# Two stacked sign convolutions on eight cores: loads in whole pairs, bands split by layer, sums of opposite sign

## Chip, cores and metric

The kernel runs on the 8 cores of one Trainium2 chip, each with 32 of the 256 channels. The metric is the device time in microseconds of the slowest core.

## The reference, cut to what matters

```python
def _conv_ref(x, kernel):            # both layers, depthwise 3x3, padding SAME
    return conv(sign(x), sign(kernel))   # sign is +1 at x >= 0, else -1

def _gn(v, G=32, eps=1e-5):          # groups of 8 channels, over one image
    m = jnp.mean(g, axis=(1, 2, 4), keepdims=True)
    s = jnp.var(g, axis=(1, 2, 4), keepdims=True)
    return ((g - m) / jnp.sqrt(s + eps)).reshape(v.shape)

x = x + _conv_ref(_gn(x), L0_kernel)     # x: 16 x 112 x 112 x 256, float32
x = x + _conv_ref(_gn(x), L1_kernel)
```

Only the sign of the normalised value is used, so each layer compares its input with the mean of its group of 8 channels over the image.

## The kernel before

A core's work is 64 items (one image, one group of 8 channels), taken as 32 pairs of images; rows lie on the 112 partitions. ScalarE sums an image (line 327) and a convolution's output (line 339), GpSimd joins the sums (line 291), and TensorE turns them into means by a matmul with a constant matrix (line 478). VectorE and GpSimd make the signs. TensorE convolves with banded weights (line 496), three matmuls a channel, and both layers add up in the same PSUM slot; VectorE adds the result to the input in place (line 438), and SyncE stores it. The bands are built at the start: taps are placed in rows, the rows are stored in HBM, and they are read back shifted by one element a partition (line 198). At the start SyncE's queue holds the first six items as single loads, with the bands between the second and the third of them.

Of the kernel before, what the change touches and what calls it, by code (L numbers as in the profile page):

```python
# [24 lines left out]
ALU = mybir.AluOpType  # L25
# [7 lines left out]
NCORES = 8  # L33
# [10 lines left out]
GROUP_ROWS = GROUP * LAYERS  # L44
GROUP_BANDS = GROUP_ROWS * BAND_ROW
# [9 lines left out]
SINGLE_PAIRS = 3  # L55
SINGLE = SINGLE_PAIRS * PAIR
# [9 lines left out]
WARM_UP = (50, 14, 4)  # L66
# [3 lines left out]
CONSTANTS = 9  # L70
FIRST_FILLS = 2
# [9 lines left out]
def sign_conv_kernel(nc, x, k, out):  # L81
    band_rows = nc.dram_tensor("band_rows", [COPIES, GROUPS, ROW_W], BYTE, kind="Internal").ap()

    with ExitStack() as ctx:
# [6 lines left out]
        pairs = sb("pairs", [H, BUFFERS, PAIR, GROUP, W], F32)  # L91
# [5 lines left out]
        minus_means0 = sb("minus_means0", [H, SLOTS, PAIR], F32)  # L97
# [3 lines left out]
        averager = sb("averager", [H, H], F32)  # L101
        idle = sb("idle", [H, M], BF16)
        probe = sb("probe", [H, 1], BF16)
        row_taps = sb("row_taps", [COPIES, GROUPS, GROUP_ROWS, TAPS, TAPS], F32)
        rows = sb("rows", [COPIES, ROW_W], FP8)
        taps = sb("taps", [GROUPS * GROUP_ROWS, TAPS, TAPS], F32)
        tap_sums = sb("tap_sums", [GROUPS * GROUP_ROWS, 3, TAPS], F32)
        sum_rows = sb("sum_rows", [GROUPS * GROUP_ROWS, BAND_ROW + 1], FP8)
# [13 lines left out]
        rows_stored = sem("rows_stored")  # L122
        bands_loaded = [sem(f"bands_loaded{g}") for g in range(GROUPS)]
        first_loaded = [sem(f"first_loaded{i}") for i in range(SINGLE)]
# [8 lines left out]
        minus_means_ready = sem("minus_means_ready")  # L133
# [12 lines left out]
        def item(i):  # L146
            return pairs[:, i // PAIR % BUFFERS, i % PAIR, :, :]
# [15 lines left out]
        def mean1_of(i):  # L163
            return means[:, i // PAIR % SLOTS, i % PAIR:i % PAIR + 1]
# [5 lines left out]
        def minus_mean0(i):  # L170
            return minus_means0[:, i // PAIR % SLOTS, i % PAIR:i % PAIR + 1]
# [15 lines left out]
        def place_taps(g):  # L187

            row = rows[:, M:M + GROUP_BANDS].rearrange("r (c d t) -> r c d t", d=TAPS, t=PITCH)
            for dy in range(TAPS):  # L190
                nc.vector.tensor_scalar(row[:, :, :, TAPS - 1 - dy], row_taps[:, g, :, dy, :],
                                        -4.0, None, ALU.mult, saturate=False).then_inc(taps_placed, 1)

        def load_bands(queue, g, parts):

            for h in range(parts.start * COPIES, parts.stop * COPIES, COPIES):
                src = bass.AP(band_rows.tensor, g * ROW_W + M + 1 - h, [[GROUPS * ROW_W - 1, COPIES], [1, REGION - 1]])
                queue.dma_start(bands[h:h + COPIES, g % BAND_RING, 0:REGION - 1].bitcast(BYTE), src
                                ).then_inc(bands_loaded[g], DMA)

        def load_sums(queue, g):
            queue.dma_start(bands[H:H + 1, g % BAND_RING, 0:GROUP_BANDS].bitcast(BYTE).rearrange("p (c t) -> p c t", c=GROUP_ROWS),
                            sum_rows[g * GROUP_ROWS:(g + 1) * GROUP_ROWS, 0:BAND_ROW].bitcast(BYTE)
                            ).then_inc(bands_loaded[g], DMA)
# [4 lines left out]
        def _(sp):  # L209
            def load_item(i):  # L210
                sp.dma_start(item(i), x[i // PAIR, :, i % PAIR, :, :]).then_inc(first_loaded[i], DMA)  # L211

# [6 lines left out]
            def store(p, channels):  # L219
                sp.dma_start(out[p, :, :, channels, :], pair(p)[:, :, channels, :]).then_inc(stored[p % BUFFERS], DMA)  # L220

            def store_rows(g):
# [3 lines left out]
            sp.dma_start(row_taps[:, :, :, :, :].rearrange("r g c a b -> r (g c a b)"),  # L226
                         bass.AP(k.tensor, 0, [[0, COPIES], [1, GROUPS * GROUP_ROWS * TAPS * TAPS]])
                         ).then_inc(row_taps_loaded, DMA)
# [12 lines left out]
            for p in range(PAIRS):  # L241
                if halved(p):
                    for half in range(HALVES):
                        sp.wait_ge(added, HALVES * p + half + 1)
                        store(p, channels_of(half))
                else:
                    sp.wait_ge(added, HALVES * (p + 1))
                    store(p, slice(0, GROUP))
                if p + FETCHED < PAIRS:
                    load(p + FETCHED)  # L250
                g = p // GROUP_PAIRS + 1
                if g < GROUPS and p % GROUP_PAIRS == STORE_ROWS_PAIR:
                    store_rows(g)
                if g < GROUPS and p % GROUP_PAIRS == LOAD_BANDS_PAIR:
                    sp.wait_ge(rows_stored, DMA * (g + 1))
                    if g >= BAND_RING:

                        sp.wait_ge(conv1_ready, HALVES * GROUP_PAIRS * (g - 1))
                    load_bands(sp, g, slice(0, H // COPIES))
                    load_sums(sp, g)  # L260
# [4 lines left out]
        def _(pool):  # L265
            fills = [(averager[:, :], 1.0 / (H * W * GROUP)),
# [19 lines left out]
            def total(p):  # L286
                pool.wait_ge(conv_sum_ready, PAIR * (p + 1))
                if p >= SUMS:
# [3 lines left out]
                                        ALU.subtract).then_inc(totals_ready, 1)  # L292

            total(0)
            for p in range(PAIRS - 1):
                if p + SLOTS < PAIRS:
                    even, odd = (p + SLOTS) * PAIR, (p + SLOTS) * PAIR + 1
                    pool.wait_ge(minus_means_ready, p + 1)
# [13 lines left out]
        def _(act):  # L312
            def sum_image(i):
                p = i // PAIR
                if i < SINGLE:
                    act.wait_ge(first_loaded[i], DMA)
                elif i % PAIR == 0:

                    whole = sum(q % BUFFERS == p % BUFFERS for q in range(SINGLE_PAIRS, p + 1))
                    act.wait_ge(loaded[p % BUFFERS], whole * DMA)  # L320
# [6 lines left out]
                nc.scalar.activation(unread[0][:, i % RING, :, :], item(i), ACT.Copy,  # L327
# [14 lines left out]
            def compare(i):  # L342
                p = i // PAIR - SLOTS
                act.wait_ge(minus_means_ready, p + 1)
# [5 lines left out]
            act.dma_start(taps[:, :, :], k.rearrange("c l a b -> (c l) a b")).then_inc(taps_loaded, DMA)  # L350
# [22 lines left out]
        def _(dve):  # L373
# [3 lines left out]
            nc.vector.memset(signs[0][96:H + 1, 0, :, :, :].bitcast(F32), twice(0xBF80)).then_inc(first_ones_set, 1)  # L377
            dve.wait_ge(row_taps_loaded, DMA)
            nc.vector.tensor_scalar(row_taps[:, 0, :, :, :], row_taps[:, 0, :, :, :], 0.0, 0.5, ALU.is_ge, ALU.subtract
# [3 lines left out]
            place_taps(0)  # L383

            dve.wait_ge(taps_loaded, DMA)
# [10 lines left out]
            nc.vector.tensor_scalar(sums, whole.unsqueeze(2).broadcast_to([GROUPS * GROUP_ROWS, TAPS, PITCH]),  # L396
# [6 lines left out]
            nc.vector.tensor_scalar(row_taps[:, 1:, :, :, :], row_taps[:, 1:, :, :, :], 0.0, 0.5, ALU.is_ge, ALU.subtract  # L403
                                    ).then_inc(row_taps_signed, 1)
            dve.wait_ge(constants_set, CONSTANTS)
# [17 lines left out]
            def bit1(p, half):  # L423
# [4 lines left out]
                for i in range(p * PAIR, (p + 1) * PAIR):  # L428
                    nc.vector.scalar_tensor_tensor(sign_of(1, i, channels), slot_of(i)[:, channels, :], mean1_of(i),  # L429
                                                   item(i)[:, channels, :], ALU.add, ALU.is_le).then_inc(sign1_ready, 1)  # L430

            def add(p, half):
# [3 lines left out]
                where = pair(p)[:, :, channels, :]  # L436
                taken = slots[0:H, p % SLOTS, channels, 0:PAIR * W].rearrange("h c (j w) -> h j c w", j=PAIR)
# [18 lines left out]
        def _(pe):  # L456
# [7 lines left out]
            def bring_own_mean0(i):  # L464
                pe.wait_ge(image_sum_ready, i + 1)
                nc.tensor.matmul(own_mean0(i), averager[:, :], image_sum(i),  # L466
# [14 lines left out]
            def conv(layer, p, half):  # L481
# [5 lines left out]
                else:  # L487
                    pe.wait_ge(sign0_ready, (p - SLOTS + 1) * PAIR)

                    pe.wait_ge(added, HALVES * (p - SLOTS) + half + 1)  # L490
                if layer == 0 and p % GROUP_PAIRS == 0 and half == 0:
                    pe.wait_ge(bands_loaded[g], (H // COPIES + 1) * DMA)
                for c in range(half * HALF, (half + 1) * HALF):
                    for dx in range(TAPS):
                        at = ((c * LAYERS + layer) * TAPS + dx) * PITCH
# [12 lines left out]
            pe.wait_ge(constants_set, CONSTANTS)  # L508
# [8 lines left out]
            conv(0, 1, 0)  # L517
            bring_means(0)
            conv(0, 1, 1)
# [10 lines left out]
def build_program():  # L530
    nc = bass.Bass("TRN2", target_bir_lowering=False)
    x = nc.dram_tensor("x", [PAIRS, H, PAIR, GROUP, W], F32, kind="ExternalInput").ap()
    k = nc.dram_tensor("k", [CC, LAYERS, TAPS, TAPS], F32, kind="ExternalInput").ap()
    out = nc.dram_tensor("out", [PAIRS, H, PAIR, GROUP, W], F32, kind="ExternalOutput").ap()
# [16 lines left out]
```

## Time and profile before

| what | value |
|---|---|
| time, median of 3 runs | 213.82 us (213.54 to 214.16) |
| profiled execution, its own time | 213.78 us |
| its span, slowest core (core 2) | 212.2 us |
| spans of the other cores | 207.1 to 211.9 us |
| busy PE, DVE, ACT, POOL | 177.5, 161.4, 151.4, 97.1 us |
| window 0 to 10 us: PE busy, DMA share | 5.43 us, 0.41 |
| window 10 to 20 us: PE busy, DMA share, granted clock | 6.46 us, 0.94, 0.55 |
| window 120 to 160 us: PE busy, DMA share, granted clock | 37.35 us, 0.99, 1.00 |
| item 0's load issued, its sum begins | 1.58 us, 5.87 us |
| item 1's load issued, its sum begins | 5.08 us, 10.36 us |
| 28 to 190 us, DVE waits for conv results (line 438) | 18.6 us in 31 waits |
| 28 to 190 us, ACT waits for loads | 1.0 us in 1 wait |

PE is TensorE, DVE is VectorE, ACT is ScalarE, POOL is GpSimd; a name with q is that engine's queue of issues. Busy times are sums over the execution, and the windows count from the span's start.

### The profile page before, as it was taken

What the parts mean: (1) busy time and instruction counts of PE and PEld (TensorE: products, weight loads), DVE (VectorE), ACT (ScalarE), POOL (GpSimd) and SP (SyncE); (2) the same over time, 40 slices, a digit from 0 to 9 for tenths busy, and PEclk for the clock granted to TensorE, in tenths of its full rate; (3) what the DMA queues carried; (4) which work ended last, traced back from release to release, by engine and by line L of the source; (5) the groups of instructions that cost most, each with busy time, mean ns of one, the idle gap of its engine ahead of it and who ended that gap; (6) DMA issues with size and microseconds to landing.
All of it is one profiled execution on the core that took longest, in us unless ns stands there. A gap on an engine that the chain in (4) does not pass through costs nothing.

```text
span 212.2 us, 5338 instructions; the slowest of 8 cores (207.1 to 212.2 us)
## 1 busy us (share of the span) xinstructions
PE 177.5 (84%) x1676; PEld 163.6 (77%) x1676; DVE 161.4 (76%) x282; ACT 151.4 (71%) x288; POOL 97.1 (46%) x135
## 2 busy tenths in 40 slices
PE   7438678699999999989999999999998998999770
PEld 7326567588888888888899888888888888888650
DVE  6312458558888888888888888889988888888861
ACT  2216598788888888888888888888888889454300
POOL 2500324516555555555555555555555555454000
PEclk9857979799999999999999999999999999999968
DMA  3499999979999999999999999999999944344445
GB/s 88 113 226 274 231 238 259 358 246 284 279 242 363 363 330 304 278 336 279 280 361 346 300 304 281 297 331 272 316 337 333 325 161 145 122 136 151 154 151 151
DMA packets 10045, 54.87 MB, mean 259 GB/s; under 512 B 1590, under 2 KB 2038, under 8 KB 10018
## 3 DMA queue, kind: packets, MB, share of 16 engines
q1 hardware_dynamic: 9854, 54.23, 83.7%
q10 hardware_dynamic: 164, 0.31, 0.5%
q8 instruction: 14, 0.23, 0.5%
q14 instruction: 13, 0.11, 0.1%
HBM read 28.19 MB, written 26.31 MB: 257 GB/s over the span
## 4 chain that ended last, share of the span: by engine, by line
PE 44%; ACT 18%; issue 18%; DMA 6%; POOL 5%; DVE 3%; ACTq 2%; SPq 2%; POOLq 0%; DVEq 0%
PE slots L496 40%; ACT unread L339 16%; DMA pairs<-x 6%; PE slots L478 5%; POOL pair_sums L291 3%; POOL signs L279 2%; ACT unread L327 2%; DVE pairs L438 1%; SPq L211 1%; ACT compared L348 1%; DVE rows L376 1%; ACTq L338 0%; DVE signs L377 0%; ACTq L326 0%; DVE signs L429 0%
## 5 line engine op out<-in xcount | busy, mean ns | idle before, releaser
L496 PE MATMUL slots<-signs,bands 113*128 113x224 bf16 x1536 | 161.3, 265 | 7.2 <-DMA bands<-sum_rows 3.3
L496 PEld LDWEIGHTS slots<-signs,bands 113*128 113x128 fp8e4 x1536 | 148.2, 100 | 13.0 <-issue 8.7
L438 DVE TENSOR_TENSOR pairs<-pairs,slots 112x896 f32<-112x896 f32 x64 | 69.6, 1087 | 23.8 <-PE slots L496 21.6
L429 DVE SCALAR_TENSOR_TENSOR signs<-slots,means,pairs 112x448 bf16<-112x448 f32 x128 | 78.8, 680 | 3.9 <-DVE means L417 0.7
L339 ACT ACTIVATE unread<-slots 112x896 bf16<-112x896 f32 x64 | 58.1, 912 | 26.3 <-PE slots L496 26.3
L327 ACT ACTIVATE unread<-pairs 112x896 bf16<-112x896 f32 x64 | 60.1, 946 | 15.8 <-DMA pairs<-x 15.8
L302 POOL TENSOR_SCALAR steep<-pairs,minus_means 112x896 bf16<-112x896 f32 x30 | 30.4, 1015 | 45.1 <-DVE minus_means L418 45.1
L348 ACT ACTIVATE compared<-pairs,minus_means 112x896 bf16<-112x896 f32 x30 | 31.1, 1036 | 4.2 <-DVE minus_means L418 3.8
L283 POOL TENSOR_SCALAR signs<-compared 112x896 bf16<-112x896 bf16 x30 | 28.6, 954 | 4.5 <-ACT compared L348 4.5
L283 POOL TENSOR_SCALAR signs<-steep 112x896 bf16<-112x896 bf16 x30 | 28.4, 948 | 4.7 <-POOL steep L302 4.7
L478 PEld LDWEIGHTS slots<-pair_sums,averager 112*112 112x112 f32 x64 | 8.7, 174 | 24.3 <-issue 24.3
L291 POOL TENSOR_TENSOR pair_sums<-pair_sums,conv_sums 112x2 f32<-112x2 f32 x32 | 6.3, 196 | 43.9 <-ACT unread L339 43.9
L478 PE MATMUL slots<-pair_sums,averager 112*112 112x4 f32 (+1 forms) x64 | 10.5, 235 | 17.0 <-POOL pair_sums L291 15.0
L339 ACT ACTIVATION_READ_ACCUMULATOR unread<-slots 112x1 f32 x64 | 12.7, 198 | 0.0
L327 ACT ACTIVATION_READ_ACCUMULATOR unread<-pairs 112x1 f32 x64 | 12.5, 196 | 0.0
L410 DVE TENSOR_SCALAR signs<-pairs,slots 112x896 bf16<-112x896 f32 x4 | 2.7, 692 | 11.7 <-PE slots L466 11.7
L417 DVE COPY means<-slots 112x4 f32<-112x4 f32 x30 | 4.7, 158 | 4.9 <-PE slots L478 4.6
L461 PE MATMUL slots<-idle 112*128 112x128 bf16 x68 | 7.0, 292 | 1.4 <-DVE idle L375 1.4
L461 PEld LDWEIGHTS slots<-idle 112*128 112x128 bf16 x68 | 6.7, 140 | 1.4 <-issue 1.4
L466 PE MATMUL slots<-pair_sums,averager 112*112 112x1 f32 x8 | 1.6, 269 | 3.5 <-POOL signs L279 3.2
L466 PEld LDWEIGHTS slots<-pair_sums,averager 112*112 112x112 f32 x8 | 1.4, 230 | 3.9 <-issue 3.9
L418 DVE TENSOR_SCALAR minus_means<-slots 112x2 f32<-112x2 f32 x30 | 4.4, 148 | 0.0
(23 smaller groups left out, 14.0 us busy)
## 6 DMA issues: line engine op xcount, KB each, us to landing
out<-pairs SPq DMA_DIRECT2D x31, 784.0 KB, 6.3
pairs<-x SPq DMA_DIRECT2D x29, 784.0 KB, 9.4
pairs<-x SPq DMA_DIRECT2D x6, 392.0 KB, 6.6
bands<-band_rows SPq DMA_DIRECT2D x14, 148.7 KB
out<-pairs SPq DMA_DIRECT2D x2, 392.0 KB, 3.4
band_rows<-rows SPq DMA_DIRECT2D x4, 152.2 KB
bands<-band_rows ACTq DMA_DIRECT2D x2, 148.7 KB
bands<-sum_rows SPq DMA_DIRECT2D x4, 5.3 KB
```

Source lines behind the costliest of these rows:

```text
L283: nc.gpsimd.tensor_scalar(sign_of(0, i, slice(0, GROUP)), (compared if i % PAIR else steep)[:, :, :], 0.0, -1.0, ALU.min, ALU.max).then_in ...
L291: nc.gpsimd.tensor_tensor(pair_sums[:, p % SUMS, 0:PAIR], image_sums(p), conv_sums[:, p % SUMS, :], ALU.subtract).then_inc(totals_ready, 1)
L302: nc.gpsimd.tensor_scalar(steep[:, :, :], item(even), minus_mean0(even), STEEP, ALU.add, ALU.mult).then_inc(steep_ready, 1)
L327: nc.scalar.activation(unread[0][:, i % RING, :, :], item(i), ACT.Copy, accum_out=image_sum(i)).then_inc(image_sum_ready, 1)
L339: nc.scalar.activation(unread[1][:, i % RING, :, :], slot_of(i), ACT.Copy, accum_out=conv_sums[:, p % SUMS, i % PAIR:i % PAIR + 1]).then_i ...
L348: nc.scalar.activation(compared[:, :, :], item(i), ACT.Sign, bias=minus_mean0(i)).then_inc(compared_ready, 1)
L417: nc.vector.tensor_copy(means[:, p % SLOTS, :], carried).then_inc(means_taken, 1)
L429: nc.vector.scalar_tensor_tensor(sign_of(1, i, channels), slot_of(i)[:, channels, :], mean1_of(i), item(i)[:, channels, :], ALU.add, ALU.i ...
L438: nc.vector.tensor_tensor(where, where, taken, ALU.subtract).then_inc(added, 1)
L461: nc.tensor.matmul(slots[:, SLOTS - 1, GROUP - 1, 0:M], idle[:, :], idle[:, :], start=True, stop=True, skip_group_check=True)
L478: nc.tensor.matmul(where, averager[:, :], what, start=False, stop=True, skip_group_check=True).then_inc(means_ready, 1)
L496: last = nc.tensor.matmul(slots[:, p % SLOTS, c, 0:PAIR * W], bands[:, g % BAND_RING, at:at + M], signs[layer][:, p % RING, c, :, dx:dx + ...
```

## The change

Six things are changed together. The first items are no longer loaded one by one but in pairs, two pairs ahead of the bands. In HBM's arrays and in the buffers the two images lie side by side within a channel. The bands of a group are ordered layer by layer; layer 0's go out on ScalarE's ring and layer 1's on SyncE's, each with a semaphore of its own. The bands wait for three of the constant fills, the first means for two, the first convolution for all ten. Sums and means are kept negative, so that one copy brings what a copy and a multiplication brought. The first `bring_means` stands behind both halves of the convolution of pair 1, and the warm-up matmuls are 56, 10 and 4.

```diff
-            load_item(0)
+            load(0)
             store_rows(0)
-            load_item(1)
-            sp.wait_ge(constants_set, CONSTANTS)
-            sp.wait_ge(rows_stored, DMA)
-            load_bands(sp, 0, slice(0, 2))
+            load(1)
             sp.wait_ge(sum_rows_ready, 3)
             load_sums(sp, 0)
-            for i in range(PAIR, SINGLE):
-                load_item(i)
-            for p in range(SINGLE_PAIRS, FETCHED):
+            sp.wait_ge(constants_set, GAPS)
+            sp.wait_ge(rows_stored, DMA)
+            load_bands(sp, 0, FIRST_BANDS, REGION - 1, layer1_loaded)
+            for p in range(2, FETCHED):
                 load(p)
...
-            fills = [(averager[:, :], 1.0 / (H * W * GROUP)),
+            mean = 1.0 / (H * W * GROUP)
+            fills = [(averager[:, :], mean), (minus_averager[:, :], -mean),
                      (bands[96:H + 1, :, GROUP_BANDS:].bitcast(F32), 0.0),
...
-            pool.wait_ge(first_ones_set, 1)
             for count, (where, value) in enumerate(fills):
                 if count == FIRST_FILLS:
                     pool.wait_ge(taps_placed, TAPS)
+                    pool.wait_ge(first_ones_set, 1)
...
-                nc.scalar.activation(unread[0][:, i % RING, :, :], item(i), ACT.Copy,
+                nc.scalar.activation(unread[0][:, i % RING, :, :], item(i), ACT.Copy, scale=-1.0,
                                      accum_out=image_sum(i)).then_inc(image_sum_ready, 1)
...
             sum_image(0)
-            act.wait_ge(constants_set, CONSTANTS)
+            act.wait_ge(constants_set, GAPS)
             act.wait_ge(rows_stored, DMA)
-            load_bands(act, 0, slice(2, 4))
+            load_bands(act, 0, 0, FIRST_BANDS, bands_loaded[0])
...
             nc.vector.memset(rows[:, :].bitcast(U32), 0).then_inc(rows_cleared, 1)
-            nc.vector.memset(signs[0][96:H + 1, 0, :, :, :].bitcast(F32), twice(0xBF80)).then_inc(first_ones_set, 1)
...
             place_taps(0)
+            nc.vector.memset(signs[0][96:H + 1, 0, :, :, :].bitcast(F32), twice(0xBF80)).then_inc(first_ones_set, 1)
...
-                    carried = means1_and_carried(p)
-                    nc.vector.tensor_copy(means[:, p % SLOTS, :], carried).then_inc(means_taken, 1)
-                    nc.vector.tensor_scalar(minus_means0[:, p % SLOTS, :], carried[:, PAIR:], -1.0, None, ALU.mult
-                                            ).then_inc(minus_means_ready, 1)
+                    nc.vector.tensor_copy(means[:, p % SLOTS, :], means1_and_carried(p)).then_inc(means_taken, 1)
...
-                where = pair(p)[:, :, channels, :]
-                taken = slots[0:H, p % SLOTS, channels, 0:PAIR * W].rearrange("h c (j w) -> h j c w", j=PAIR)
+                where = pair(p)[:, channels, :, :]
+                taken = slots[0:H, p % SLOTS, channels, 0:PAIR * W].rearrange("h c (j w) -> h c j w", j=PAIR)
...
+                if p == 0 and half == 0:
+                    pe.wait_ge(constants_set, CONSTANTS)
+                    if layer == 1:
+                        pe.wait_ge(layer1_loaded, H // COPIES * DMA)
                 if layer == 0 and p % GROUP_PAIRS == 0 and half == 0:
-                    pe.wait_ge(bands_loaded[g], (H // COPIES + 1) * DMA)
+                    pe.wait_ge(bands_loaded[g], (H // COPIES + LAYERS) * DMA)
...
-            pe.wait_ge(constants_set, CONSTANTS)
+            pe.wait_ge(constants_set, AVERAGERS)
             bring_own_mean0(0)
...
             conv(0, 1, 0)
+            conv(0, 1, 1)
             bring_means(0)
-            conv(0, 1, 1)
```

## Rows read from the trace of the kernel before

**Rows 1.** Timeline, start: start us, duration us, engine, line, operation, tiles, count, idle before.

```profile
4.79 4.33 POOL L279 MEMSET signs<- 17x912 f32 x7
...
9.26 1.01 ACTq L198 DMA_DIRECT2D bands<-band_rows  x2
...
15.77 4.01 PE L496 MATMUL slots<-signs,bands 113*128 113x224 bf16 x24 [3.28 <-DMA bands<-sum_rows]
...
25.94 0.95 ACT L327 ACTIVATE unread<-pairs 112x896 bf16<-112x896 f32 x1 [2.29 <-DMA pairs<-x]
```

**Rows 2.** Timeline of one pair in mid-kernel, VectorE.

```profile
134.87 0.15 DVE L417 COPY means<-slots 112x4 f32<-112x4 f32 x1
134.94 0.15 DVE L418 TENSOR_SCALAR minus_means<-slots 112x2 f32<-112x2 f32 x1
135.19 2.46 DVE L429 SCALAR_TENSOR_TENSOR signs<-slots,means,pairs 112x448 bf16<-112x448 f32 x4
```

**Rows 3.** Chain of waits, last pair: start us, duration us, what.

```profile
200.87 0.16 DVE means L421
...
201.19 0.09 DVE signs L429
```

More of the change, by code:

```diff
@@ L43 @@
 BAND_ROW = TAPS * PITCH
-GROUP_ROWS = GROUP * LAYERS
-GROUP_BANDS = GROUP_ROWS * BAND_ROW
+LAYER_BANDS = GROUP * BAND_ROW
+GROUP_BANDS = LAYERS * LAYER_BANDS
+FIRST_BANDS = LAYER_BANDS + M - PITCH
 REGION = GROUP_BANDS + M - PITCH + 1
@@ L54 @@
 FETCHED = 8
-SINGLE_PAIRS = 3
-SINGLE = SINGLE_PAIRS * PAIR
 SLOTS = 2
@@ L65 @@
 PLACE_PAIR, STORE_ROWS_PAIR, LOAD_BANDS_PAIR = 0, 1, 3
-WARM_UP = (50, 14, 4)
+WARM_UP = (56, 10, 4)
 RING = 2
@@ L69 @@
 HALVED = 1
-CONSTANTS = 9
-FIRST_FILLS = 2
+CONSTANTS = 10
+FIRST_FILLS = 4
+AVERAGERS = 2
+GAPS = 3
 DMA = 16
@@ L89, in sem @@
             return ctx.enter_context(nc.semaphore(name))
-        pairs = sb("pairs", [H, BUFFERS, PAIR, GROUP, W], F32)
+        pairs = sb("pairs", [H, BUFFERS, GROUP, PAIR, W], F32)
         bands = sb("bands", [H + 1, BAND_RING, REGION], FP8)
@@ L101, in sign_conv_kernel @@
         averager = sb("averager", [H, H], F32)
+        minus_averager = sb("minus_averager", [H, H], F32)
         idle = sb("idle", [H, M], BF16)
         probe = sb("probe", [H, 1], BF16)
-        row_taps = sb("row_taps", [COPIES, GROUPS, GROUP_ROWS, TAPS, TAPS], F32)
+        row_taps = sb("row_taps", [COPIES, GROUPS, GROUP, LAYERS, TAPS, TAPS], F32)
         rows = sb("rows", [COPIES, ROW_W], FP8)
-        taps = sb("taps", [GROUPS * GROUP_ROWS, TAPS, TAPS], F32)
-        tap_sums = sb("tap_sums", [GROUPS * GROUP_ROWS, 3, TAPS], F32)
-        sum_rows = sb("sum_rows", [GROUPS * GROUP_ROWS, BAND_ROW + 1], FP8)
+        taps = sb("taps", [LAYERS * CC, TAPS, TAPS], F32)
+        tap_sums = sb("tap_sums", [LAYERS * CC, 3, TAPS], F32)
+        sum_rows = sb("sum_rows", [LAYERS * CC, BAND_ROW + 1], FP8)
         slots = ctx.enter_context(nc.psum_tensor("slots", [M, SLOTS, GROUP, SLOT_PITCH], F32))
@@ L122, in sign_conv_kernel @@
         rows_stored = sem("rows_stored")
+        layer1_loaded = sem("layer1_loaded")
         bands_loaded = [sem(f"bands_loaded{g}") for g in range(GROUPS)]
-        first_loaded = [sem(f"first_loaded{i}") for i in range(SINGLE)]
         loaded = [sem(f"loaded{b}") for b in range(BUFFERS)]
@@ L132, in sign_conv_kernel @@
         means_taken = sem("means_taken")
-        minus_means_ready = sem("minus_means_ready")
         compared_ready = sem("compared_ready")
@@ L146, in item @@
         def item(i):
-            return pairs[:, i // PAIR % BUFFERS, i % PAIR, :, :]
+            return pairs[:, i // PAIR % BUFFERS, :, i % PAIR, :]
         def channels_of(half):
@@ L161, in means1, with minus_mean1 @@
             return slots[0:H, p % SLOTS, 0, MEAN1_AT:MEANS0_AT]
-        def mean1_of(i):
+        def minus_mean1(i):
             return means[:, i // PAIR % SLOTS, i % PAIR:i % PAIR + 1]
@@ L170, in minus_mean0 @@
         def minus_mean0(i):
-            return minus_means0[:, i // PAIR % SLOTS, i % PAIR:i % PAIR + 1]
+            at = PAIR + i % PAIR
+            return means[:, i // PAIR % SLOTS, at:at + 1]
         def image_sums(p):
@@ L187, in place_taps, with load_bands, load_sums @@
         def place_taps(g):
-            row = rows[:, M:M + GROUP_BANDS].rearrange("r (c d t) -> r c d t", d=TAPS, t=PITCH)
+            row = rows[:, M:M + GROUP_BANDS].rearrange("r (l c d t) -> r l c d t", l=LAYERS, d=TAPS, t=PITCH)
             for dy in range(TAPS):
-                nc.vector.tensor_scalar(row[:, :, :, TAPS - 1 - dy], row_taps[:, g, :, dy, :],
+                nc.vector.tensor_scalar(row[:, :, :, :, TAPS - 1 - dy],
+                                        row_taps[:, g, :, :, dy, :].rearrange("r c l d -> r l c d"),
                                         -4.0, None, ALU.mult, saturate=False).then_inc(taps_placed, 1)
[L194 to L198, printed above, removed]
+        def load_bands(queue, g, first, end, signal):
+            for h in range(0, H, COPIES):
+                src = bass.AP(band_rows.tensor, g * ROW_W + M + 1 - h + first,
+                              [[GROUPS * ROW_W - 1, COPIES], [1, end - first]])
+                queue.dma_start(bands[h:h + COPIES, g % BAND_RING, first:end].bitcast(BYTE), src).then_inc(signal, DMA)
+        def load_sums(queue, g):
+            for layer in range(LAYERS):
+                channel = layer * CC + g * GROUP
+                where = bands[H:H + 1, g % BAND_RING, layer * LAYER_BANDS:(layer + 1) * LAYER_BANDS]
+                queue.dma_start(where.bitcast(BYTE).rearrange("p (c t) -> p c t", c=GROUP),
+                                sum_rows[channel:channel + GROUP, 0:BAND_ROW].bitcast(BYTE)
                                 ).then_inc(bands_loaded[g], DMA)
[L201 to L204, printed above, removed]
         block = ctx.enter_context(nc.Block())
@@ L209, in _ @@
         def _(sp):
-            def load_item(i):
-                sp.dma_start(item(i), x[i // PAIR, :, i % PAIR, :, :]).then_inc(first_loaded[i], DMA)
             def load(p):
@@ L219, in store @@
             def store(p, channels):
-                sp.dma_start(out[p, :, :, channels, :], pair(p)[:, :, channels, :]).then_inc(stored[p % BUFFERS], DMA)
+                sp.dma_start(out[p, :, channels, :, :], pair(p)[:, channels, :, :]).then_inc(stored[p % BUFFERS], DMA)
             def store_rows(g):
@@ L224, in store_rows @@
                 sp.dma_start(band_rows[:, g, :], rows[:, :].bitcast(BYTE)).then_inc(rows_stored, DMA)
[L226 to L227 removed]
+            sp.dma_start(row_taps[:, :, :, :, :, :].rearrange("r g c l a b -> r (g c l a b)"),
+                         bass.AP(k.tensor, 0, [[0, COPIES], [1, CC * LAYERS * TAPS * TAPS]])
                          ).then_inc(row_taps_loaded, DMA)
[L229 removed]
+            load(0)
             store_rows(0)
[L231 to L234 removed]
+            load(1)
             sp.wait_ge(sum_rows_ready, 3)
             load_sums(sp, 0)
[L237 to L239 removed]
+            sp.wait_ge(constants_set, GAPS)
+            sp.wait_ge(rows_stored, DMA)
+            load_bands(sp, 0, FIRST_BANDS, REGION - 1, layer1_loaded)
+            for p in range(2, FETCHED):
                 load(p)
@@ L258, in _ @@
                         sp.wait_ge(conv1_ready, HALVES * GROUP_PAIRS * (g - 1))
-                    load_bands(sp, g, slice(0, H // COPIES))
+                    load_bands(sp, g, 0, REGION - 1, bands_loaded[g])
                     load_sums(sp, g)
@@ L291, in total @@
                 nc.gpsimd.tensor_tensor(pair_sums[:, p % SUMS, 0:PAIR], image_sums(p), conv_sums[:, p % SUMS, :],
-                                        ALU.subtract).then_inc(totals_ready, 1)
+                                        ALU.add).then_inc(totals_ready, 1)
             total(0)
@@ L297, in _ @@
                     even, odd = (p + SLOTS) * PAIR, (p + SLOTS) * PAIR + 1
-                    pool.wait_ge(minus_means_ready, p + 1)
+                    pool.wait_ge(means_taken, p + 1)
                     if p:
@@ L314, in sum_image @@
                 p = i // PAIR
[L315 to L320, printed above, removed]
+                if i % PAIR == 0:
+                    act.wait_ge(loaded[p % BUFFERS], (p // BUFFERS + 1) * DMA)
                 if p >= SUMS:
@@ L343, in compare @@
                 p = i // PAIR - SLOTS
-                act.wait_ge(minus_means_ready, p + 1)
+                act.wait_ge(means_taken, p + 1)
                 if p:
@@ L348, in compare @@
                 nc.scalar.activation(compared[:, :, :], item(i), ACT.Sign, bias=minus_mean0(i)).then_inc(compared_ready, 1)
-            act.dma_start(taps[:, :, :], k.rearrange("c l a b -> (c l) a b")).then_inc(taps_loaded, DMA)
+            for layer in range(LAYERS):
+                act.dma_start(taps[layer * CC:(layer + 1) * CC, :, :], k[:, layer, :, :]).then_inc(taps_loaded, DMA)
             act.wait_ge(idle_set, 1)
@@ L376, in _ @@
             nc.vector.memset(rows[:, :].bitcast(U32), 0).then_inc(rows_cleared, 1)
-            nc.vector.memset(signs[0][96:H + 1, 0, :, :, :].bitcast(F32), twice(0xBF80)).then_inc(first_ones_set, 1)
             dve.wait_ge(row_taps_loaded, DMA)
-            nc.vector.tensor_scalar(row_taps[:, 0, :, :, :], row_taps[:, 0, :, :, :], 0.0, 0.5, ALU.is_ge, ALU.subtract
+            nc.vector.tensor_scalar(row_taps[:, 0, :, :, :, :], row_taps[:, 0, :, :, :, :], 0.0, 0.5, ALU.is_ge, ALU.subtract
                                     ).then_inc(row_taps_signed, 1)
@@ L383, in _ @@
             place_taps(0)
-            dve.wait_ge(taps_loaded, DMA)
+            nc.vector.memset(signs[0][96:H + 1, 0, :, :, :].bitcast(F32), twice(0xBF80)).then_inc(first_ones_set, 1)
+            dve.wait_ge(taps_loaded, LAYERS * DMA)
             nc.vector.tensor_scalar(taps[:, :, :], taps[:, :, :], 0.0, 0.5,
@@ L395, in _ @@
             sums = sum_rows[:, 0:BAND_ROW].rearrange("c (d t) -> c d t", d=TAPS)
-            nc.vector.tensor_scalar(sums, whole.unsqueeze(2).broadcast_to([GROUPS * GROUP_ROWS, TAPS, PITCH]),
+            nc.vector.tensor_scalar(sums, whole.unsqueeze(2).broadcast_to([LAYERS * CC, TAPS, PITCH]),
                                     2.0, None, ALU.mult, saturate=False).then_inc(sum_rows_ready, 1)
@@ L402, in _ @@
                                     saturate=False).then_inc(sum_rows_ready, 1)
-            nc.vector.tensor_scalar(row_taps[:, 1:, :, :, :], row_taps[:, 1:, :, :, :], 0.0, 0.5, ALU.is_ge, ALU.subtract
+            nc.vector.tensor_scalar(row_taps[:, 1:, :, :, :, :], row_taps[:, 1:, :, :, :, :], 0.0, 0.5, ALU.is_ge, ALU.subtract
                                     ).then_inc(row_taps_signed, 1)
-            dve.wait_ge(constants_set, CONSTANTS)
+            dve.wait_ge(first_ones_set, 1)
             def sign0(i):
@@ L428, in bit1 @@
                 for i in range(p * PAIR, (p + 1) * PAIR):
-                    nc.vector.scalar_tensor_tensor(sign_of(1, i, channels), slot_of(i)[:, channels, :], mean1_of(i),
-                                                   item(i)[:, channels, :], ALU.add, ALU.is_le).then_inc(sign1_ready, 1)
+                    nc.vector.scalar_tensor_tensor(sign_of(1, i, channels), slot_of(i)[:, channels, :], minus_mean1(i),
+                                                   item(i)[:, channels, :], ALU.subtract, ALU.is_le).then_inc(sign1_ready, 1)
             def add(p, half):
@@ L465, in bring_own_mean0 @@
                 pe.wait_ge(image_sum_ready, i + 1)
-                nc.tensor.matmul(own_mean0(i), averager[:, :], image_sum(i),
+                nc.tensor.matmul(own_mean0(i), minus_averager[:, :], image_sum(i),
                                  start=True, stop=True, skip_group_check=True).then_inc(own_mean0_ready, 1)
@@ L490, in conv @@
                     pe.wait_ge(added, HALVES * (p - SLOTS) + half + 1)
+                if p == 0 and half == 0:
+                    pe.wait_ge(constants_set, CONSTANTS)
+                    if layer == 1:
+                        pe.wait_ge(layer1_loaded, H // COPIES * DMA)
                 if layer == 0 and p % GROUP_PAIRS == 0 and half == 0:
-                    pe.wait_ge(bands_loaded[g], (H // COPIES + 1) * DMA)
+                    pe.wait_ge(bands_loaded[g], (H // COPIES + LAYERS) * DMA)
                 for c in range(half * HALF, (half + 1) * HALF):
                     for dx in range(TAPS):
-                        at = ((c * LAYERS + layer) * TAPS + dx) * PITCH
+                        at = ((layer * GROUP + c) * TAPS + dx) * PITCH
                         last = nc.tensor.matmul(
@@ L531, in build_program @@
     nc = bass.Bass("TRN2", target_bir_lowering=False)
-    x = nc.dram_tensor("x", [PAIRS, H, PAIR, GROUP, W], F32, kind="ExternalInput").ap()
+    x = nc.dram_tensor("x", [PAIRS, H, GROUP, PAIR, W], F32, kind="ExternalInput").ap()
     k = nc.dram_tensor("k", [CC, LAYERS, TAPS, TAPS], F32, kind="ExternalInput").ap()
-    out = nc.dram_tensor("out", [PAIRS, H, PAIR, GROUP, W], F32, kind="ExternalOutput").ap()
+    out = nc.dram_tensor("out", [PAIRS, H, GROUP, PAIR, W], F32, kind="ExternalOutput").ap()
     sign_conv_kernel(nc, x, k, out)
@@ L539 @@
 def kernel(x, L0_conv_kernel, L1_conv_kernel):
-    x = np.asarray(x).reshape(N // PAIR, PAIR, H, W, NCORES, GROUPS, GROUP).transpose(4, 5, 0, 2, 1, 6, 3)
-    x = np.ascontiguousarray(x).reshape(NCORES, PAIRS, H, PAIR, GROUP, W)
+    x = np.asarray(x).reshape(N // PAIR, PAIR, H, W, NCORES, GROUPS, GROUP).transpose(4, 5, 0, 2, 6, 1, 3)
+    x = np.ascontiguousarray(x).reshape(NCORES, PAIRS, H, GROUP, PAIR, W)
     k = np.stack([np.asarray(a).reshape(TAPS, TAPS, C).transpose(2, 0, 1)
@@ L548 @@
     out = np.stack([res.results[c]["out"] for c in range(NCORES)])
-    out = out.reshape(NCORES, GROUPS, N // PAIR, H, PAIR, GROUP, W).transpose(2, 4, 3, 6, 0, 1, 5)
+    out = out.reshape(NCORES, GROUPS, N // PAIR, H, GROUP, PAIR, W).transpose(2, 5, 3, 6, 0, 1, 4)
     return np.ascontiguousarray(out).reshape(N, H, W, C)
```

1 line of the change is left out of this document (removed).

## The prediction
> The change acts in two places. At the start the first real convolution waits for its bands until 15.77 us; they were issued only at 9.26 us, when the last fill had ended at 9.12 us, and ScalarE still waits for pair 3's load until 25.94 us [rows 1]. In the window from 0 to 10 us the DMA engines are busy for 0.41 of the time, from 10 to 20 us for 0.94, so the early loads are late because they were issued late.
>
> After the change pairs 0 and 1 are queued from 1.58 and about 5 us, and nothing waits for all the fills. Against that, item 0's sum now waits for a whole pair: item 0 alone took 4.3 us, so I estimate about 8 us for both. Layer 0's bands stand behind that sum in ScalarE's queue, and four issues at 0.5 us each [rows 1] put the last one near 10.5 us. Landing like before, some 4 us later, they let the convolution start near 14.5 us, 1.3 us earlier. Loads for pairs 2 and 3 should land three to five microseconds earlier, and the wait before 25.94 us [rows 1] goes, which gives perhaps 1 us more. The sum at the start is about 2.3 us.
>
> In the steady part I expect nothing. VectorE's loop of signs, convolution and add sets the pace, but the dropped multiplication is hidden: from the copy to the first sign it is 0.32 us with it [rows 2] and 0.32 us without it, in the last pair [rows 3]. ScalarE hardly waits for loads after 28 us (1.0 us), so an earlier start should last to the end. The new order of images leaves the instructions their sizes.
>
> 213.8 less 2.3 is 211.5 us. The strongest way to the other side: ScalarE's four issues, behind a pair that lands at 9 us, share the rings with pairs 1 and 2, layer 0's bands land at 17 us and everything starts later, for about 215.0 us. I predict 211.5 us, between 209.3 and 214.0, with chances of 0.75 for faster, 0.13 for no change and 0.12 for slower.

## The result and the profile after

| | before | after |
|---|---|---|
| time, median | 213.97 us (213.54 to 214.16, 4 runs) | 210.97 us (210.21 to 211.74, 4 runs) |
| ratio, 95% interval | | 0.9863 (0.9814 to 0.9912) |
| span of the slowest core / median of the 8 cores | 212.2 / 209.0 us | 208.6 / 206.6 us |
| first convolution starts, median of the cores | 15.7 us | 13.7 us |
| means of pair 0 copied, median of the cores | 24.7 us | 22.8 us |
| means of pair 3 copied: median, slowest core | 43.5, 46.6 us | 41.5, 43.3 us |
| from the means of pair 3 to those of pair 30, median | 148.9 us | 148.7 us |

The kernel is faster by 3.0 us or 1.4%, clear of the noise since the interval ends below 1. Of the traces below only that of the kernel with its bands split by rows is of a slow execution, with cores 4 to 7 longer and at a lower granted clock, so it is read on cores 0 to 3. The last row says where the time did not come from: from pair 3 to pair 30 nothing is gained. The next fence is the timeline of the slowest core (core 2) of the kernel after, from the start, with the lines that answer to [rows 1].

```profile
4.35 0.35 SPq L219 DMA_DIRECT2D pairs<-x  x1
5.13 3.27 POOL L280 MEMSET signs<- 17x912 f32 x6 [2.39 <-DVE signs L381]
...
7.42 0.95 ACT L324 ACTIVATE unread<-pairs 112x896 bf16<-112x896 f32 x1 [3.88 <-DMA pairs<-x]
...
7.63 0.92 ACTq L201 DMA_DIRECT2D bands<-band_rows  x2
...
8.57 1.78 ACTq L201 DMA_DIRECT2D bands<-band_rows  x2
...
8.61 0.40 PE L461 MATMUL slots<-pair_sums,minus_averager 112*112 112x1 f32 x2 [2.07 <-ACT unread L324]
...
10.40 0.95 ACT L324 ACTIVATE unread<-pairs 112x896 bf16<-112x896 f32 x1 [1.94 <-issue]
...
11.35 0.93 ACT L324 ACTIVATE unread<-pairs 112x896 bf16<-112x896 f32 x1
...
13.26 4.64 PE L495 MATMUL slots<-signs,bands 113*128 113x224 bf16 x24 [0.72 <-DVE signs L408]
...
19.64 4.64 PE L495 MATMUL slots<-signs,bands 113*128 113x224 bf16 x24 [1.18 <-DVE signs L408]
...
21.66 0.94 ACT L324 ACTIVATE unread<-pairs 112x896 bf16<-112x896 f32 x1
```

The bands go out at 7.63 us, not 9.26, and the fills (POOL, to 8.40 us) no longer matter. The convolution starts at 13.26 us and the wait named beside it is no longer for bands but for signs; so it is on six of the eight cores, while before the change all eight waited for bands. Item 6's sum, which stood at 25.94 us behind a wait for its load [rows 1], begins at 21.66 us without one. In the same trace from 0 to 28 us (stretch, then busy time and count of PE, PEld, DVE, ACT, POOL, granted clock, DMA share, GB/s):

```profile
0.00:10.00 10.00, 6.52 (x68) 6.24 (x68) 5.46 (x16) 2.53 (x4) 4.22 (x14) 0.94 0.73 193
10.00:20.00 10.00, 6.61 (x38) 5.34 (x38) 1.99 (x3) 4.91 (x11) 0.00 (x0) 0.50 0.88 241
20.00:28.00 8.00, 5.98 (x34) 4.78 (x33) 2.62 (x5) 6.79 (x14) 3.11 (x5) 0.50 1.01 293
```

The DMA share of the first 10 us rose from 0.41 to 0.73. At the granted clock of 0.50 pair 1's convolution, 24 matmuls, takes 4.64 us; on the same core before the change half of it, at the high level, took 1.32 us:

```profile
21.44 1.32 PE L496 MATMUL slots<-signs,bands 113*128 113x224 bf16 x12 [1.03 <-DVE signs L410]
```

The chain of waits of the same core shows what now sets the start (start us, duration us, what):

```profile
3.98 3.58 DMA band_rows<-rows
...
7.63 0.56 ACTq L201
...
8.57 1.09 ACTq L201
...
9.69 0.66 ACTq L201
...
10.40 0.66 ACT unread L324
...
11.59 0.52 PE slots L461 x2
...
12.20 0.71 DVE signs L408
...
13.26 4.64 PE slots L495 x24
```

It is the store of the rows into HBM (3.98 to 7.56 us), without which no band can be read back, then ScalarE's four issues of bands, and only then the sum of item 1 that stands behind them in its queue. The steady loop of the kernel after, on VectorE, and the copy and first sign of the last pair in the chain of waits, which answer to [rows 2] and [rows 3]:

```profile
37.89 0.15 DVE L414 COPY means<-slots 112x4 f32<-112x4 f32 x1
38.22 2.46 DVE L424 SCALAR_TENSOR_TENSOR signs<-slots,means,pairs 112x448 bf16<-112x448 f32 x4 [0.17 <-DVE means L414]
```

```profile
197.65 0.16 DVE means L416
...
197.97 0.09 DVE signs L424
```

From copy to sign it is 0.33 and 0.32 us, as it was in the kernel before, where a multiplication stood between them in mid-kernel.

### The profile page after: what moved, and what is told of

It reads as the page before. It is cut to its first block, busy times and chain, and to the rows that moved or that the text cites. A ratio compares the mean times of both kernels' runs of the same rounds, so it can differ in the third digit from the quotient of the medians.

```text
span 208.6 us, 5320 instructions; the slowest of 8 cores (203.5 to 208.6 us)
## 1 busy us (share of the span) xinstructions
PE 179.9 (86%) x1678; PEld 164.9 (79%) x1678; DVE 159.2 (76%) x252; ACT 151.2 (72%) x288; POOL 96.5 (46%) x136
## 4 chain that ended last, share of the span: by engine, by line
PE 49%; issue 16%; ACT 13%; DMA 9%; DVE 5%; ACTq 3%; POOL 2%; POOLq 0%; SPq 0%; DVEq 0%
PE slots L495 45%; ACT unread L336 12%; DMA pairs<-x 6%; PE slots L473 4%; DVE pairs L433 3%; POOL pair_sums L292 2%; DMA band_rows<-rows 2%; DVE signs L424 1%; ACTq L201 1%; DMA row_taps<-k 1%; DVE signs L408 1%; ACT unread L324 0%; PE slots L461 0%; ACTq L335 0%; ACTq L323 0%
## 5 line engine op out<-in xcount | busy, mean ns | idle before, releaser
L495 PE MATMUL slots<-signs,bands 113*128 113x224 bf16 x1536 | 164.2, 267 | 6.8 <-DVE signs L424 4.5
L433 DVE TENSOR_TENSOR pairs<-pairs,slots 112x896 f32<-112x896 f32 x64 | 69.6, 1088 | 22.6 <-PE slots L495 20.3
L303 POOL TENSOR_SCALAR steep<-pairs,means 112x896 bf16<-112x896 f32 x30 | 30.3, 1011 | 49.4 <-DVE means L414 49.4
L345 ACT ACTIVATE compared<-pairs,means 112x896 bf16<-112x896 f32 x30 | 31.1, 1038 | 6.4 <-DVE means L414 6.1
L473 PEld LDWEIGHTS slots<-pair_sums,averager 112*112 112x112 f32 x64 | 9.1, 183 | 18.7 <-issue 18.6
L336 ACT ACTIVATION_READ_ACCUMULATOR unread<-slots 112x1 f32 x64 | 12.7, 198 | 0.0
L324 ACT ACTIVATION_READ_ACCUMULATOR unread<-pairs 112x1 f32 x64 | 12.6, 197 | 0.0
L280 POOL MEMSET signs<- 112x32 bf16 (+1 forms) x7 | 3.5, 505 | 3.1 <-DVE signs L381 2.4
L461 PEld LDWEIGHTS slots<-pair_sums,minus_averager 112*112 112x112 f32 x8 | 1.7, 278 | 4.0 <-issue 3.9
L461 PE MATMUL slots<-pair_sums,minus_averager 112*112 112x1 f32 x8 | 1.7, 296 | 3.6 <-ACT unread L324 3.6
## 6 DMA issues: line engine op xcount, KB each, us to landing
pairs<-x SPq DMA_DIRECT2D x32, 784.0 KB, 10.5
bands<-band_rows SPq DMA_DIRECT2D x12, 148.7 KB
```

What stands on the lines that cost most here:

```text
L303: nc.gpsimd.tensor_scalar(steep[:, :, :], item(even), minus_mean0(even), STEEP, ALU.add, ALU.mult).then_inc(steep_ready, 1)
L336: nc.scalar.activation(unread[1][:, i % RING, :, :], slot_of(i), ACT.Copy, accum_out=conv_sums[:, p % SUMS, i % PAIR:i % PAIR + 1]).then_i ...
L345: nc.scalar.activation(compared[:, :, :], item(i), ACT.Sign, bias=minus_mean0(i)).then_inc(compared_ready, 1)
L433: nc.vector.tensor_tensor(where, where, taken, ALU.subtract).then_inc(added, 1)
L473: nc.tensor.matmul(where, averager[:, :], what, start=False, stop=True, skip_group_check=True).then_inc(means_ready, 1)
L495: last = nc.tensor.matmul(slots[:, p % SLOTS, c, 0:PAIR * W], bands[:, g % BAND_RING, at:at + M], signs[layer][:, p % RING, c, :, dx:dx + ...
```

## Why the slowest core before was 3 us behind the others

On core 2 before, the loads of pairs 3 and 5 came late after the first convolution as well (the sums at 25.94 and 33.49 us below are those of their first images). This is ScalarE's timeline of that core; the number in brackets is its idle time and what ended it.

```profile
25.94 0.95 ACT L327 ACTIVATE unread<-pairs 112x896 bf16<-112x896 f32 x1 [2.29 <-DMA pairs<-x]
...
27.82 1.03 ACT L348 ACTIVATE compared<-pairs,minus_means 112x896 bf16<-112x896 f32 x1
28.75 0.90 ACT L339 ACTIVATE unread<-slots 112x896 bf16<-112x896 f32 x1
...
33.49 0.95 ACT L327 ACTIVATE unread<-pairs 112x896 bf16<-112x896 f32 x1 [0.99 <-DMA pairs<-x]
...
36.31 0.90 ACT L339 ACTIVATE unread<-slots 112x896 bf16<-112x896 f32 x1
```

Image sums stand ahead of the sums of a convolution in ScalarE's order, and until ScalarE is four pairs ahead each pair has four of them. What a load is late by is therefore passed to line 339, from there to the means, and TensorE waits:

```profile
31.23 0.33 PE L478 MATMUL slots<-pair_sums,averager 112*112 112x4 f32 x2 [1.25 <-POOL pair_sums L291]
...
38.78 0.33 PE L478 MATMUL slots<-pair_sums,averager 112*112 112x4 f32 x2 [2.47 <-POOL pair_sums L291]
```

That core took 22.3 us from the means of pair 0 to those of pair 3, where the median is 19.0 us; cores 6 and 7 took 20.1 and 20.3 us. After the change the slowest core takes 18.7 us for it and no core more than 19.3 us.

## Experiments

All times are in us. Each ratio is taken against runs of the kernel before made beside it: their medians were 213.97 us for the kernel after, 214.18 us for the early bands and for TensorE kept busy, and 212.24 us for the other four. The columns from the third on are of one traced execution, medians of the 8 cores and in the last column the slowest core's span. In the row of the bands split by rows they are of cores 0 to 3, for which the kernel after has 13.7, 19.8, 23.1, 42.3 and 208.6.

| kernel | ratio to before (95%) | 1st conv. starts | pair 1's conv. starts | means 0 | means 3 | longest span |
|---|---|---|---|---|---|---|
| before | 1 | 15.7 | 21.8 | 24.7 | 43.5 | 212.2 |
| after | 0.9863 (0.9814 to 0.9912) | 13.7 | 19.7 | 22.8 | 41.5 | 208.6 |
| before + early bands | 0.9916 (0.988 to 0.9952) | 13.1 | 19.2 | 22.2 | 42.0 | 209.1 |
| after, waits for all fills | 0.9965 (0.9916 to 1.0013) | 15.0 | 20.8 | 23.5 | 42.5 | 211.2 |
| after, pair 1 behind the bands | 1.0076 (1.0037 to 1.0115) | 12.7 | 23.1 | 27.9 | 46.2 | 213.1 |
| after, bands split by rows (cores 0 to 3) | 1.0003 (0.9958 to 1.0047) | 14.4 | 20.6 | 24.0 | 42.2 | 208.8 |
| after, multiplication back | 0.988 (0.9804 to 0.9957) | 13.5 | 19.7 | 22.4 | 41.2 | 210.4 |
| after, TensorE kept busy | 0.9844 (0.9755 to 0.9934) | 13.7 | 17.9 | 22.1 | 40.8 | 207.5 |

### The waits for all fills put back

```diff
-            sp.wait_ge(constants_set, GAPS)
+            sp.wait_ge(constants_set, CONSTANTS)
...
-            act.wait_ge(constants_set, GAPS)
+            act.wait_ge(constants_set, CONSTANTS)
...
-            pe.wait_ge(constants_set, AVERAGERS)
+            pe.wait_ge(constants_set, CONSTANTS)
```

GpSimd's fills also start behind VectorE's memset of the signs again, and that memset stands ahead of the row taps.

> The changed kernel with the waits for all ten constant fills put back, the fills starting behind VectorE's first memset as before. Theory 1 (the start-up gain comes from bands that are issued early): the bands go out near 9.5 us instead of 7.6 us, the first convolution of the cores starts near 15.5 us instead of 13.7 us, and the time goes back by 1.5 to 2 us, to about 212.8. Theory 2 (it comes from the pair loads that stand ahead of the bands): the first convolution starts a little later, but the pairs are there, and the time stays within 0.7 us of 211.0. Theory 3 (it comes from layer 0's bands going first): as theory 2.

The ratio is 0.9965, so 1.0% of the 1.4% goes (0.9965 / 0.9863 = 1.010; from the two intervals I estimate 0.3 to 1.7%). On seven of its eight cores, the slowest (core 3) among them, the bands are what the convolution waits for again:

```profile
9.52 1.89 ACTq L201 DMA_DIRECT2D bands<-band_rows  x4
...
15.68 4.63 PE L495 MATMUL slots<-signs,bands 113*128 113x224 bf16 x24 [2.09 <-DMA bands<-band_rows]
```

As a share of the kernel before it means 0.9965 x 213.97 = 213.2 us. This is theory 1's outcome (212.8 us); theories 2 and 3 expected to stay within 0.7 us of 211.0.

### Pair 1's load behind the bands

```diff
             load(0)
             store_rows(0)
-            load(1)
             sp.wait_ge(sum_rows_ready, 3)
...
-            for p in range(2, FETCHED):
+            for p in range(1, FETCHED):
                 load(p)
```

> The changed kernel with pair 1's load put behind the bands in SyncE's queue, as its two items stood before. Theory 2: the sums of items 2 and 3, which begin at 11 to 13 us in the changed kernel, begin at 16 to 19 us again, the DMA engines idle more before 10 us, loads 2, 3 and 4 come later, and the time goes back by 2 to 3 us, to about 213.5. Theory 1: the sums come later but the convolution of pair 0 hides most of it, the first convolution starts earlier still since the bands share with less, and the time stays within 0.7 us of 211.0.

It is slower than the kernel before by 0.8%. The first convolution is the earliest of all, at 12.7 us, and gains nothing by it, because the second one now waits. ScalarE on core 7:

```profile
20.29 0.95 ACT L323 ACTIVATE unread<-pairs 112x896 bf16<-112x896 f32 x1 [9.00 <-DMA pairs<-x]
```

The sum of item 2 begins at a median of 19.5 us, later than the 16.9 us of the kernel before, where the item was a load of its own. So in this kernel the load in whole pairs does harm unless pair 1 stands ahead of the bands. Theory 1 expected less than 0.7 us from this and was wrong here; theory 2's direction holds and its size was too small (about 213.5 us expected, 1.0076 x 213.97 = 215.6 us measured).

### Bands split by rows again

```diff
-            load_bands(sp, 0, FIRST_BANDS, REGION - 1, layer1_loaded)
+            load_bands(sp, 0, 0, REGION - 1, bands_loaded[0], 0, H // 2)
...
-            load_bands(act, 0, 0, FIRST_BANDS, bands_loaded[0])
+            load_bands(act, 0, 0, REGION - 1, bands_loaded[0], H // 2, H)
```

> The changed kernel with the first bands again split by rows between the two rings, both layers in one transfer, one semaphore for all. Theory 3: twice the bytes must land ahead of the first convolution, half of them on SyncE's ring behind pair 1, so it starts 1.5 us later than in the changed kernel (15 us), and the time is near 212.5. Against that, ScalarE has two issues instead of four ahead of item 1's sum. Theories 1 and 2: the time stays within 0.7 us of 211.0.

The ratio is 1.0003: the gain is gone. Half of layer 0's bands is again in SyncE's ring, behind pair 1 and behind the sum rows, and each transfer holds both layers. On each of cores 0 to 3 the first convolution waits for bands again, and starts at 14.0 to 16.4 us (12.6 to 14.5 us in the kernel after). On core 0:

```profile
16.36 3.89 PE L493 MATMUL slots<-signs,bands 113*128 113x224 bf16 x20 [4.15 <-DMA bands<-band_rows]
```

The sum of item 1 does come earlier with two issues ahead of it instead of four (9.6 against 10.9 us, medians of the four cores), to no use. Theory 3's direction holds and its size was half of the loss: 0.9863 x 213.97 is 211.0 us, 1.0003 x 213.97 is 214.0 us, against 212.5 expected. The loss stands in the times alone: in the trace these four cores have their means of pair 3 at 42.2 us, no later than the same cores of the kernel after (42.3 us). Which of late issue, shared ring and twice the bytes delays the bands is not separated.

### The multiplication put back

```diff
+                    nc.vector.tensor_scalar(minus_means0[:, p % SLOTS, :], carried[:, PAIR:], -1.0, None, ALU.mult
+                                            ).then_inc(minus_means_ready, 1)
...
-                act.wait_ge(means_taken, p + 1)
+                act.wait_ge(minus_means_ready, p + 1)
```

GpSimd waits for it likewise; its result is not used.

> The changed kernel with the multiplication by -1 put back behind each copy of the means, and ScalarE and GpSimd waiting for it; its result is not used. If it is hidden, as from the copy to the first sign it is 0.32 us in both traces, the stretch from the means of pair 3 to those of pair 30 stays at 148.7 us and the time at 211.0 within 0.5 us. The rival, that the dropped work of VectorE pays 0.1 us a pair and something else in the new layout takes it back, gives 151 to 152 us in that stretch and a time near 214.

From the means of pair 3 to those of pair 30 the median is 148.6 us (148.7 in the kernel after), and the ratio is 0.988 against 0.9863, well inside both intervals. In mid-kernel on core 1 the sign again starts 0.33 us after the copy:

```profile
133.51 0.15 DVE L417 COPY means<-slots 112x4 f32<-112x4 f32 x1
133.59 0.15 DVE L418 TENSOR_SCALAR minus_means<-slots 112x2 f32<-112x2 f32 x1
133.84 2.46 DVE L429 SCALAR_TENSOR_TENSOR signs<-slots,means,pairs 112x448 bf16<-112x448 f32 x4
```

The multiplication is hidden under the sign's wait for the copy.

### Early bands alone, in the kernel before

```diff
-            sp.wait_ge(constants_set, CONSTANTS)
+            sp.wait_ge(constants_set, GAPS)
...
-            act.wait_ge(constants_set, CONSTANTS)
+            act.wait_ge(constants_set, GAPS)
...
-            pe.wait_ge(constants_set, CONSTANTS)
+            pe.wait_ge(constants_set, AVERAGER)
```

With it go the fills that start at once, VectorE's memset behind the row taps, VectorE's own wait for the fills, and the first convolution's wait for all of them.

> The kernel before with one part of the change alone: the fills begin at once, the bands wait for the gap fills alone, the first means for the averager, the first convolution for all fills. Item loads, the split of the bands by rows and all else are as before. Theory 1 (bands issued early are the cause, and the rest only must not stand in their way): bands go out near 7.5 us, the first convolution starts near 14 us instead of 15.7 us, and the time falls by 1.5 to 2 us, a ratio near 0.992. The rival (the pair loads ahead of the bands are the cause; bands that go early only move their wait): the first convolution starts near 14 us but that of pair 1 still waits for items 2 and 3, whose sums begin no earlier than 16 and 18 us, so it starts at 20.5 us or later instead of 21.8, and the ratio is 0.996 or more.

The ratio is 0.9916, 0.84% of the 1.37%, as theory 1 had it. The bands go out earlier even than in the kernel after, on core 2 at 6.23 us:

```profile
6.23 1.00 ACTq L200 DMA_DIRECT2D bands<-band_rows  x2
6.23 0.75 SPq L200 DMA_DIRECT2D bands<-band_rows  x2
```

The first convolution starts at 13.1 us and still waits for bands on all eight cores (1.0 to 3.6 us; 2.2 to 3.8 us before), so the bands set its start, and not the means, which wait for fewer fills as well. In SyncE's queue the bands stand ahead of items 2 to 5, so the wait for the fills had held these loads too: pair 2 has landed at a median of 19.7 us, against 21.7 us before and 18.9 us in the kernel after (by the semaphores of the loads). Pair 1's convolution starts at 19.2 us, where the rival said 20.5 or later. What is left shows on its slowest core (core 2): pairs 3 and 5 are still late, and TensorE waits for the sums twice.

```profile
22.74 0.95 ACT L329 ACTIVATE unread<-pairs 112x896 bf16<-112x896 f32 x1 [1.96 <-DMA pairs<-x]
...
30.04 0.95 ACT L329 ACTIVATE unread<-pairs 112x896 bf16<-112x896 f32 x1 [0.75 <-DMA pairs<-x]
```

```profile
28.03 0.33 PE L480 MATMUL slots<-pair_sums,averager 112*112 112x4 f32 x2 [1.48 <-POOL pair_sums L293]
...
35.34 0.51 PE L480 MATMUL slots<-pair_sums,averager 112*112 112x4 f32 x2 [2.28 <-POOL pair_sums L293]
```

Its means of pair 3 come at 44.5 us there, 43.3 us on the slowest core of the kernel after. From the means of pair 0 to those of pair 3 cores 2, 6 and 7 took 23.0, 21.1 and 21.3 us. In none of the kernels that load all images in pairs, wherever pair 1 or the bands stand in the queues, did a core take more than 19.4 us. So this part of the gain comes from something that they all share, the loads in pairs, the new layout or the order of the images, and not from the place of pair 1; which of them it is stays open.

### TensorE kept busy

```diff
-WARM_UP = (56, 10, 4)
+WARM_UP = (92, 28, 12, 14)
...
             bring_own_mean0(3)
+            warm_up(WARM_UP[3])
```

> The changed kernel with more warm-up matmuls (92, 28 and 12 instead of 56, 10 and 4) and 14 more behind the own means of pair 1, so that TensorE is nearly never idle before pair 1's convolution. Theory (what keeps part of the earlier start from reaching the end is TensorE's low clock after its idle times, which on the slowest core lasts to 32.6 us): the first two pairs' convolutions take 2.3 to 2.7 us instead of 4.6 us, the means of pair 0 come 2 to 4 us earlier, and the time falls by 2 to 3 us below the changed kernel's, a ratio to the kernel before near 0.975. Rival (the clock is granted by other causes, or the loads are the next limit): the low stretches stay or the wait moves to ScalarE's sums, and the ratio stays at 0.983 to 0.990.

The clock did what the theory said on six of the eight cores; on the other two the first convolution still took 4.0 and 4.1 us. The time went as the rival said. On core 5, the slowest:

```profile
14.76 2.48 PE L495 MATMUL slots<-signs,bands 113*128 113x224 bf16 x24 [0.48 <-DMA bands<-band_rows]
...
18.89 2.48 PE L495 MATMUL slots<-signs,bands 113*128 113x224 bf16 x24 [0.55 <-DVE signs L408]
...
20.55 0.95 ACT L324 ACTIVATE unread<-pairs 112x896 bf16<-112x896 f32 x1 [1.30 <-DMA pairs<-x]
...
22.66 0.33 PE L473 MATMUL slots<-pair_sums,averager 112*112 112x4 f32 x2 [1.29 <-ACT unread L324]
...
23.75 0.95 ACT L324 ACTIVATE unread<-pairs 112x896 bf16<-112x896 f32 x1 [1.23 <-DMA pairs<-x]
```

Both convolutions take 2.48 us instead of 4.64, and then ScalarE waits for pairs 2 and 3. The ratio, 0.9844 (0.9755 to 0.9934), can't be told from the 0.9863 of the kernel after; as wide as it is, it does not rule out a gain of 1% either, and the median core does have its means of pair 3 0.7 us earlier. With the clock up, the loads are the next limit.

## Why the prediction was right

The forecast was 211.5 us, between 209.3 and 214.0; measured were 210.97 us against 213.97 us, a ratio of 0.9863 (0.9814 to 0.9912). **The main cause is that the first bands, and the loads behind them in SyncE's queue, no longer wait for all constant fills.** With that part alone put into the old kernel the ratio was 0.9916 (0.988 to 0.9952), and with it alone taken out of the new one 0.9965 (0.9916 to 1.0013). The rest goes with the loads in pairs, and the parts don't add up, see below. That the sum came so near is in part luck: several of its terms were off and cancelled.

- **The first convolution starts earlier, for its bands were issued only when the last fill had ended.** Right, and more than forecast: 14.5 us was forecast, 1.3 us earlier; it was 13.3 us on the slowest core and 13.7 us as the median, 2.5 and 2.1 us earlier. The mis-sized term was the landing of the bands, put at 4 us after the last issue: it took at most 2.9 us, as the convolution began then and had waited for signs and not for bands. That the last issue ended at 10.35 us as forecast (10.5) was luck. Pair 0, put at about 8 us from its issue at 1.58 us, would have been there at 9.6 us and four issues of 0.5 us would have ended at 11.6 us, so the forecast did not follow from its own terms; pair 0's first sum began after 5.9 us (7.42 us), and the issues took 2.7 us instead of 2.0. In the new trace what stands ahead of the convolution is ScalarE's own queue: four issues from 7.63 to 10.35 us and behind them the sum of item 1 at 10.40 us. The Trainium skill, "DMA: Bandwidth & Descriptors", section "Queues, rings and completion order", has each DMA engine take turns between the queues that have work. No run here shows it: pair 1, queued on SyncE's ring at 4.35 us, was there when its first image's sum began without a wait at 11.35 us, ahead of the convolution that needs the bands, so the bands may simply have come behind it.
- **Pairs 2 and 3 land three to five microseconds earlier, and this gives 1 us.** Right in kind. By the semaphores of the loads pairs 2 and 3 landed 4.6 and 5.2 us earlier on the slowest core (core 2 in both traces; 17.7 and 20.6 us), and 2.8 and 2.4 us earlier as medians. ScalarE's wait of 2.29 us for pair 3 is gone, and the sum of its first image begins 4.3 us earlier (21.66 against 25.94 us). But the time that this gives is made on three cores alone. The median from the means of pair 0 to those of pair 3 was 19.0 us before and is 18.7 us after; the old slowest core took 22.3 us (two more 20.1 and 20.3 us), because late loads of pairs 3 and 5 hold up ScalarE's sums of the convolution and then TensorE, by 1.25 us at 31.23 us and 2.47 us at 38.78 us, and the new slowest core 18.7 us. The place of pair 1 is not what cures it: no kernel with loads in pairs took more than 19.4 us on any core, whether pair 1 stood ahead of the bands or behind them, while with early bands alone in the old kernel the same three cores took 21.1 to 23.0 us. On the slowest core this part gave 3.7 us and the first convolution nothing: its 2.5 us were lost again by the means of pair 0 (24.2 us before, 24.6 us after).
- **That loss is a low clock, and the prediction did not have it.** On the slowest core of the new kernel TensorE's granted clock was 0.50, the level of 1.2 GHz, from 10 to 28 us, so both convolutions of the first two pairs took 4.64 us; in the old kernel each half of the second one took 1.32 us on that core, at the high level. TensorE had been idle for 2.07 us before the first mean; but three other cores were idle for longer there (2.15 to 3.02 us) and had the high level back for pair 1's convolution, which took 2.48 us on seven of the eight, so why this core stayed low is open. The means of pair 0 now stand behind the whole of that convolution and so pay its price in full. The Trainium skill, "TensorE: Matmul & The Clock Gate", section "What's actually happening", says that the clock follows how busy the engine has been. The runs agree: with more warm-up matmuls in the gaps both took 2.48 us on six of the eight cores, the slowest among them. Yet no fall of the time is shown (0.9844, 0.9755 to 0.9934), and that core's ScalarE waited for pairs 2 and 3 instead, 1.30 and 1.23 us. Two errors of the sum, a first convolution forecast too late and no term for the clock, worked against each other.
- **Nothing in the steady part, as the dropped multiplication is hidden.** Right. From the means of pair 3 to those of pair 30 it is 148.9 us before, 148.7 us after, and 148.6 us with the multiplication put back. That kernel's ratio was 0.988 against 0.9863.
- **The way to a slower time, ScalarE's issues behind a whole pair and bands that land at 17 us.** It did not come, but it was near. With the bands split by rows again, which puts half of layer 0's bytes into SyncE's ring behind pair 1, the first convolution started at up to 16.4 us on cores 0 to 3 and the ratio was 1.0003 (0.9958 to 1.0047). With pair 1's load put behind the bands, it was 1.0076 (1.0037 to 1.0115): slower than the old kernel.

The put-backs cost 1.0, 1.4 and 2.2% of the new kernel's time (0.9965, 1.0003 and 1.0076, each over 0.9863), together far more than the 1.4% that all parts bring. These are the wait for all fills, the bands split by rows and pair 1's load behind the bands. The traces suggest how. The first convolution needs bands and signs of pair 0, the second pair 1 and the end of the first; each takes the later of two. A whole-pair load makes pair 1 come later than single items did if it stands behind the bands (19.5 us against 16.9 us for its first sum). With pair 1 ahead of them, the bands that share its ring are what the first convolution waits for, though whether pair 1 delays them, or their later issue, or their greater number of bytes, is not shown. Of the kernels tried, only the one with layer 0's bands on the other ring, pair 1 in front and no wait for all fills has both early. Neither the split by layer nor the new load order was tried alone in the old kernel, and what each would do there stays open, as does the share of the new place of the first means and of the order of the images.

## What to carry to other kernels

When a wait ends a start-up, ask which of the things it counts the waiter needs, and wait for those alone: a counter over all constants had held the bands until 9.26 us on the slowest core, and the loads queued behind them; with that wait alone made narrower they went out at 6.23 us. When one queue carries both bulk loads and a small transfer that gates the first work, try the small one on another ring (here the kernel lost 1.4% when half of it went back), and look at what stands behind its issues in that engine's own queue. With several cores judge a start-up change by the slowest core as well as by the median: here they gained from different parts of the change.

## What the runs showed of the hardware

- Issues in ScalarE's queue hold up its own work: the four issues took 2.7 us (7.63 to 10.35 us), and the sum behind them found its engine idle for 1.94 us with nothing named but "issue".
- The granted clock of cores that run the same program differs: in the kernel after, core 2 stayed at the low level until after 28 us, with TensorE busy for 5.98 of the 8 us from 20 us on, and core 0 ran pair 1's convolution in 2.48 us, core 2 the same one in 4.64 us. In three of the four timed executions the slowest core was the one with the lowest mean clock (0.929 to 0.930), so the slowest core is in good part the one that the clock left behind.
- With all 8 cores in their steady part the clock granted to core 2 was 1.00 from 40 to 200 us in the kernel after.
